# The turned row maxima of an attention kernel move from the maxima's PSUM ring to the scores' ring

### What does this kernel compute?

```python
q = _apply_rope(q, cos, sin)          # [B, T, 32, 16]
k = _apply_rope(k, cos, sin)          # [B, T, 8, 16], each head repeated for 4 query heads
scores = jnp.einsum('bhtd,bhsd->bhts', q, k) / jnp.sqrt(jnp.float32(hd))
weights = jax.nn.softmax(scores, axis=-1)
out = jnp.einsum('bhts,bhsd->bhtd', weights, v)
```

### What does the change do?

The turned maxima no longer take a place in the ring of two of the maxima but one in the ring of three of the scores, in the order of the ring, behind block `TURN_AT` of each item. The maxima's groups now alternate strictly between their two places. The turn is issued behind the `weigh` of the half step of group 1; before, it was issued ahead of the first product of group 2. The blocks behind the turn wait for other events: the first two for one exponential more than before, the third, whose place the turn had, for the second split of VectorE (`shift_read`).

```diff
-    ENTRIES = GROUPS + 1
+    TURN_AT = (NS - AHEAD) * REP + REP - 1
     RING = 3
...
+        def ring_place(q):
+            return (q + 1 + min((q + BLOCKS - TURN_AT - 1) // BLOCKS, NI - 1)) % RING
+
+        def turn_place(i):
+            return ((i - 1) * (BLOCKS + 1) - (BLOCKS - TURN_AT - 1) if i > 1 else 0) % RING
...
-            def place(r, g):
-                return (r * ENTRIES + g + (1 if g >= SHIFT_AT else 0)) % 2
-            def entry_free(i, r, at):
-                at -= 2
-                if at < 0:
-                    i, at = i - 1, at + ENTRIES
-                if i < 0:
-                    return
-                if at == SHIFT_AT:
-                    if i == 0:
-                        entry_free(i, r, at)
-                    else:
-                        pe.wait_ge(shift_read, i)
-                else:
-                    g = at if at < SHIFT_AT else at - 1
-                    pe.wait_ge(max_scores_read, i * GROUPS + g + 1)
+            def entry_free(i, g):
+                if i * GROUPS + g >= 2:
+                    pe.wait_ge(max_scores_read, i * GROUPS + g - 1)
...
-                ps = ps_m[place(rr, g)]
+                ps = ps_m[g % 2]
...
-            def turn_shift(i, rr):
+            def turn_shift(i):
                 pe.wait_ge(rowmax_ready, i)
-                entry_free(i, rr, SHIFT_AT if i < NI else SHIFT_AT - 2)
-                ps = ps_m[(rr * ENTRIES + SHIFT_AT) % 2]
-                nc.tensor.matmul(ps[0:2 * UNITS, 0, 0:P], rowmax[:, :], identf[:, :], start=True, stop=True)\
+                if i > 1:
+                    pe.wait_ge(probs_ready, (i - 2) * BLOCKS + TURN_AT + 1 - (RING - 1))
+                nc.tensor.matmul(ps_s[turn_place(i)][0:2 * UNITS, 0:P], rowmax[:, :], identf[:, :], start=True, stop=True)\
                     .then_inc(rowmax_turned, 1)

             def maxima(i, rr, n, g, sides):
...
-                if g == SHIFT_AT and FIRST in sides and i > 0:
-                    turn_shift(i, rr)
-                max_scores(i, rr, n, g, sides)
+                if i < NI:
+                    max_scores(i, rr, n, g, sides)
...
             def scores(n, r, s, x, first):
...
-                if q >= RING:
-                    pe.wait_ge(probs_ready, q - RING + 1)
+                last = min((q - TURN_AT - 1) // BLOCKS, NI - 2)
+                since = q - last * BLOCKS - TURN_AT - 1 if last >= 0 else q
+                if since == RING - 1:
+                    pe.wait_ge(shift_read, last + 2)
+                elif q >= RING:
+                    pe.wait_ge(probs_ready, q - RING + 1 + (1 if since < RING - 1 else 0))
...
                         if parts[h] and wi >= 0:
                             weigh(wi, wi % 2, ws, parts[h])
+                        if g == SHIFT_AT - 1 and item <= NI:
+                            turn_shift(item)
...
-                ps, par = ps_m[(rr * ENTRIES + SHIFT_AT) % 2][0:2 * UNITS, 0, 0:P], (rr - 1) % 2
+                ps, par = ps_s[turn_place(i)][0:2 * UNITS, 0:P], (rr - 1) % 2
```

More of the change, by code:

```diff
@@ L529, in max_scores @@
                             pe.wait_ge(q_loaded[r], (n * U // NQ + rr // NQ + 1) * NLOAD * 16)
-                        entry_free(i, rr, g + (1 if g >= SHIFT_AT else 0))
+                        entry_free(i, g)
                     rows = slice(side * SIDE, side * SIDE + SHIFT)
@@ L535, in max_scores @@
                         last.then_inc(max_scores_ready, 1)
-            def turn_shift(i, rr):
+            def turn_shift(i):
                 pe.wait_ge(rowmax_ready, i)
-                entry_free(i, rr, SHIFT_AT if i < NI else SHIFT_AT - 2)
-                ps = ps_m[(rr * ENTRIES + SHIFT_AT) % 2]
-                nc.tensor.matmul(ps[0:2 * UNITS, 0, 0:P], rowmax[:, :], identf[:, :], start=True, stop=True)\
+                if i > 1:
+                    pe.wait_ge(probs_ready, (i - 2) * BLOCKS + TURN_AT + 1 - (RING - 1))
+                nc.tensor.matmul(ps_s[turn_place(i)][0:2 * UNITS, 0:P], rowmax[:, :], identf[:, :], start=True, stop=True)\
                     .then_inc(rowmax_turned, 1)
             def maxima(i, rr, n, g, sides):
-                if i >= NI:
-                    if i == NI and g == SHIFT_AT and FIRST in sides:
-                        turn_shift(i, rr)
-                    return
-                if g == SHIFT_AT and FIRST in sides and i > 0:
-                    turn_shift(i, rr)
-                max_scores(i, rr, n, g, sides)
+                if i < NI:
+                    max_scores(i, rr, n, g, sides)
             def scores(n, r, s, x, first):
@@ L560, in scores @@
                     pe.wait_ge(shift_loaded[r % NQ], (n * U // NQ + r // NQ + 1) * 2 * NSHIFT * 16)
-                if q >= RING:
-                    pe.wait_ge(probs_ready, q - RING + 1)
+                last = min((q - TURN_AT - 1) // BLOCKS, NI - 2)
[4 more added lines that the diff above has]
+                    pe.wait_ge(probs_ready, q - RING + 1 + (1 if since < RING - 1 else 0))
                 rows = slice(side * SIDE, side * SIDE + ROWS)
-                nc.tensor.matmul(ps_s[q % RING][:, :], kT[r // NCH % 2][rows, s * P:(s + 1) * P],
+                nc.tensor.matmul(ps_s[ring_place(q)][:, :], kT[r // NCH % 2][rows, s * P:(s + 1) * P],
                                  qT[r % NQ][rows, x // 2 * CH:(x // 2 + 1) * CH], start=True, stop=True)\
@@ L586, in _ @@
             for g in range(2 * AHEAD):
+                if g == SHIFT_AT:
+                    turn_shift(1)
                 maxima(1, 1, 0, g, SIDES)
@@ L624, in _ @@
                             act.wait_ge(probs_used, i * NS + s - NR + 1)
-                        nc.scalar.activation(probs[s % NR][:, j * CH:(j + 1) * CH], ps_s[q % RING][:, :],
+                        nc.scalar.activation(probs[s % NR][:, j * CH:(j + 1) * CH], ps_s[ring_place(q)][:, :],
                                              ACT.Exp).then_inc(probs_ready, 1)
@@ L635, in row_max @@
                 u, kb = g // KB, g % KB
-                ps = ps_m[(rr * ENTRIES + g + (1 if g >= SHIFT_AT else 0)) % 2]
+                ps = ps_m[g % 2]
                 dve.wait_ge(max_scores_ready, i * GROUPS + g + 1)
```

### What does the profiler show before the change?

One profiled execution on the slowest core, in us unless ns is written; L12 is line 12 of the kernel. 1 busy time (PEld: TensorE's weight loads), 2 busy tenths in 40 slices (PEclk: granted clock), 3 DMA queues, 4 the chain that ended last, 5 costly groups with the idle time before them and its releaser, 6 DMA issues. The chain is left out here.

```text
span 3610.9 us, 72628 instructions
## 1 busy us (share of the span) xinstructions
PE 3444.5 (95%) x28702; PEld 1527.1 (42%) x28703; DVE 3028.4 (84%) x3331; ACT 2578.2 (71%) x4774; POOL 523.1 (14%) x607
## 2 busy tenths in 40 slices
PE   8949999999999999999999999999999989799987
PEld 5623333333333333333333333333333345477764
DVE  4559999999999999999999999999999546555537
ACT  2206888888888888888888888888888945333323
POOL 3340111001000000100010010001000003455540
PEclk9968999999999999999999999999999999899998
DMA  4563011102011110201021010102010066456668
GB/s 136 151 189 92 25 37 30 23 14 57 22 21 41 31 23 20 57 14 23 19 58 23 14 55 21 24 14 57 14 29 29 25 218 225 178 105 112 116 143 219
DMA packets 124885, 244.17 MB, mean 68 GB/s; under 512 B 29728, under 2 KB 33216, under 8 KB 121504
## 3 DMA queue, kind: packets, MB, share of 16 engines
q1 hardware_dynamic: 72864, 118.99, 12.1%
q0 software_dynamic: 37360, 89.41, 10.6%
q10 hardware_dynamic: 14352, 31.46, 2.4%
HBM read 137.18 MB, written 101.52 MB: 66 GB/s over the span
## 5 line engine op out<-in xcount | busy, mean ns | idle before, releaser
L638 DVE TENSOR_REDUCE blockmax<-ps_m 128x2 f32<-128x1024 f32 x2048 | 2494.6, 1225 | 101.4 <-PE ps_m L532 79.5
L625 ACT ACTIVATE probs<-ps_s 128x512 f32<-128x512 f32 x4096 | 2224.2, 596 | 420.9 <-PE ps_s L564 403.7
L532 PE MATMUL ps_m<-kT,qT 48*128 48x512 f32 x4096 | 1491.3, 457 | 52.4 <-DMA qT<-scratch_q_parts 34.2
L564 PE MATMUL ps_s<-qT,kT 50*128 50x512 f32 x4096 | 1522.0, 449 | 18.1 <-ACT probs L625 18.1
L578 PE MATMUL ps_o<-probs,vs 128*32 128x256 f32 x16384 | 1296.5, 391 | 0.0
L564 PEld LDWEIGHTS ps_s<-qT,kT 50*128 50x128 f32 x4096 | 622.1, 185 | 862.1 <-ACT probs L625 800.0
L578 PEld LDWEIGHTS ps_o<-probs,vs 128*32 128x32 f32 x16384 | 329.3, 108 | 736.0 <-ACT probs L625 363.2
L532 PEld LDWEIGHTS ps_m<-kT,qT 48*128 48x128 f32 x4096 | 595.8, 187 | 92.8 <-DVE blockmax L638 55.9
L421 POOL COPY vs<-v_all 128x256 f32<-128x256 f32 x64 | 25.5, 399 | 2195.3 <-PE ps_o L578 2181.3
L1025 PE MATMUL ps_w<-wo,attnT 128*128 128x512 f32 x256 | 126.1, 640 | 13.3 <-DMA gate<-in_gate_wT 13.3
L1431 POOL DMA_INDIRECT scratch_total<-moe_y,moe_entry x72 | 114.2, 1586 | 154.2 <-ACT moe_y L1537 84.7
(11 more groups left out here) (211 smaller groups left out, 2212.1 us busy)
## 6 DMA issues: line engine op xcount, KB each, us to landing
qT<-scratch_q_parts SPq DMA_DIRECT2D x384, 64.0 KB, 2.2
scratch_q_parts<-stage SPq DMA_DIRECT2D x32, 512.0 KB, 6.2
kT<-scratch_k_parts SPq DMA_DIRECT2D x96, 128.0 KB, 4.7
scratch_total<-zero POOLq DMA_DIRECT2D x36, 256.0 KB, 8.6
xt<-in_xT SPq DMA_DIRECT2D x8, 1024.0 KB, 5.3
scratch_attnT<-result SPq DMA_DIRECT2D x256, 32.0 KB
attnT<-scratch_attnT SPq DMA_DIRECT2D x8, 1024.0 KB, 8.9
x<-in_x SPq DMA_DIRECT2D x32, 256.0 KB, 3.5
```

The source lines that it names most:

```text
L532: last = nc.tensor.matmul(ps[:, side, :], qT[r][rows, u * P:(u + 1) * P], kT[kr][rows, kb * CH:(kb + 1) * CH], start=True, stop=True)
L564: nc.tensor.matmul(ps_s[q % RING][:, :], kT[r // NCH % 2][rows, s * P:(s + 1) * P], qT[r % NQ][rows, x // 2 * CH:(x // 2 + 1) * CH], start ...
L625: nc.scalar.activation(probs[s % NR][:, j * CH:(j + 1) * CH], ps_s[q % RING][:, :], ACT.Exp).then_inc(probs_ready, 1)
L638: nc.vector.reduce_max(blockmax[rr % 2][:, :, u, kb], ps[:, :, :], AX.X).then_inc(max_scores_read, 1)
```

### What were the times without the change?

| | before |
|---|---|
| median of 3 executions | 3615.41 us (3603.06 to 3622.43) |
| profiled execution | 3612.7 us, span 3610.9 us |
| TensorE matmul (PE) busy | 3444.5 us, 95% of the span |
| VectorE (DVE) busy | 3028.4 us, 84% |
| ScalarE (ACT) busy | 2578.2 us, 71% |
| row maxima of groups, DVE L638 | 2048 of 1225 ns, 2494.6 us |
| exponentials, ACT L625 | 4096, 2224.2 us |
| scores for the maxima, PE L532 | 4096, 1491.3 us |
| scores, PE L564 | 4096, 1522.0 us |
| weighing, PE L578 | 16384, 1296.5 us |

### Did it help?

The edit saved 1.2% of the run time.

The changed kernel takes 3575.57 us (median of 4 executions, 3574.47 to 3579.44) against 3618.92 us of before on the same chip (3603.06 to 3624.29, 4 executions): ratio 0.9882, interval 0.986 to 0.9903, 43 us faster.

A forecast was written before the change was run, and what follows sets the result against it. TensorE and VectorE, both nearly full, were taken to pace groups at 1.24 us; 0.87 - 0.39 = 0.48 us per item, less nothing or a tenth, about 0.44 over 62 items, gives 27 us: 3588 us, range 3573 to 3610.

The forecast's parts named there:

- An item pays 1.16 us beside its groups, 0.87 of it at the turn.: Attention: items come 40.84 us apart against 39.68 for 32 groups; the step over the turn takes 2.11 us, not 1.24.
- The products of group 2 wait until group 1 is reduced; without that wait, what stays is the turn, 0.39 us.: At the turn, in the maxima's ring of two: removing the wait saves 0.87 - 0.39 = 0.48 us per item.
- 0.44 us per item: Forecast net gain of each attention item; over 62 items it gives 27 us.
- VectorE allows it: its idle 0.23 us behind the splits and 0.45 us at the item's end can go, as the second comes from TensorE's lost lead.: VectorE, at the turn and item's end: 0.68 us idle leaves room; TensorE leaves the turn without a lead.
- The third score block's wait for the second split adds nothing or a tenth.: TensorE behind the turn: split done at 1015.19, TensorE there at about 1015.37, so nothing or a tenth is added.
- The fear that ScalarE would starve: Scores' ring, one place lent out, holds TensorE for VectorE's split: some 0.3 us more per item, 3634 us; slower 0.06.

### Why the kernel became faster by more than forecast, and by another mechanism

Forecast were 3588 us (3573 to 3610), from 27 us less; measured were 3575.6 us, 43 less. The direction was right, the place in the program too, the mechanism only in part. That the time lies inside the range owes something to luck: the forecast priced the place alone, and with the place alone the kernel takes 3610.0 us, the very end of the range.

Time of one item, in us, by what was altered:

| turn issued | in the maxima's ring | in the scores' ring | maxima's ring, reductions halved | scores' ring, reductions halved |
|---|---|---|---|---|
| inside the next half step, within a pair | 40.77 (before) | 40.65 | 40.65 | not run |
| between the two pairs | not run | 40.40 | not run | not run |
| behind the weighing | 40.77 | 40.09 (after) | 40.15 (mean of 40.09 and 40.21) | 40.09 |

**The main cause.** The kernel is 43 us faster (3618.9 to 3575.6 us, ratio 0.9882, 0.986 to 0.9903) because each of some 62 attention items is 0.68 us shorter, and this takes two things together. The turn of the row maxima no longer stands between two products that run side by side on different rows of TensorE, nor as a section of its own between half-row products; and the products of the next group no longer wait until VectorE has reduced the group before. The new order of issue alone (the turn behind the weighing, still in the maxima's ring) gave nothing (ratio 1.0, 0.9986 to 1.0013). The new place alone (the turn in the scores' ring, issued where it was before) gave 10.5 us (0.9974, 0.9963 to 0.9985), 0.12 us per item. Given the new place, the new order is worth 0.56 us per item: 0.25 us for keeping the pair together and 0.31 us for standing next to the weighing, which uses all 128 rows as the turn does. The two parts hide each other, since either of them, the turn inside the pair or the wait, breaks the same pair of products: with both there they overlap, with one gone the other still holds TensorE.

**"An item pays 1.16 us beside its groups, 0.87 of it at the turn."** Right. The gain came from this step of 2.11 us, which is now 1.44 us.

**"The products of group 2 wait until group 1 is reduced; without that wait, what stays is the turn, 0.39 us."** This is the step that failed, twice. TensorE's rows in the kernel before, behind the turn at 1014.17, show both the wait and the lone product:

```profile
1012.50 0.50 PE L564 MATMUL ps_s<-qT,kT 50*128 50x512 f32 x1
1012.51 0.73 PE L532 MATMUL ps_m<-kT,qT 48*128 48x512 f32 x2
...
1013.74 0.50 PE L564 MATMUL ps_s<-qT,kT 50*128 50x512 f32 x1
...
1014.61 0.19 PEld L532 LDWEIGHTS ps_m<-kT,qT 48*128 48x128 f32 x2 [0.33 <-DVE blockmax L638]
1014.62 0.50 PE L532 MATMUL ps_m<-kT,qT 48*128 48x512 f32 x2
```

In the usual step score block and maxima product start together (1012.50 and 1012.51); here the maxima product comes 0.88 us behind. With the place alone changed it still comes 0.75 us behind, the wait gone. The wait was there, but it was not what the 0.87 us were made of: with the turn still inside the pair, removing the wait by another ring or by halving the reductions (each reads half of its columns, the other half of the keys is left out) left 1.98 to 1.99 us of the 2.11, and an item of 40.65 us both times. The forecast gave the order of issue no price, although the score block of 1013.74 us and the turn behind it were in the rows it used. And the turn's price is not its record of 0.39 us: it is 0.20 us behind the weighing, 0.51 us between two pairs and 1.99 - 1.24 = 0.75 us inside a pair. Two errors met: too much credit to the place, no credit to the order. With 0.44 us per item the forecast came to 27 us, 0.68 us give 42. A smaller slip did no harm: a group holds two score blocks and not four (4096 in 2048 groups), and the sum does not use their number.

**"VectorE allows it: its idle 0.23 us behind the splits and 0.45 us at the item's end can go, as the second comes from TensorE's lost lead."** VectorE did allow 0.68 us, but not from there. The 0.23 us went; the 0.45 us stand unchanged in the kernel after, although TensorE loses only 0.20 us at the turn, so its lost lead there was not their cause, and that 0.23 + 0.45 equals the gain is chance. Both engines looked full, after the change as before (busy time by stretch of the kernel after; columns: us, busy time and instructions of PE, PEld, DVE, ACT, POOL, granted clock, DMA share, GB/s):

```profile
277.00:2800.00 2523.00, 2503.56 (x24080) 950.41 (x24078) 2461.91 (x2198) 2194.07 (x4058) 152.39 (x246) 0.99 0.12 33
```

VectorE is busy 2461.91 of 2523 us, 97.6%. But with VectorE's reductions halved in the changed kernel (busy 1436.81 us in the same stretch) an item still took 40.09 us: TensorE sets the pace, and VectorE has little to spare. Every eighth item holds one more VectorE instruction of 0.94 us and is 0.30 us longer, and with halved reductions this excess is gone.

The room comes from records that are longer than the time VectorE needs before it goes on. Two reductions behind the splits of the kernel after:

```profile
1010.19 1.20 DVE L636 TENSOR_REDUCE blockmax<-ps_m 128x2 f32<-128x1024 f32 x1
1011.32 1.20 DVE L636 TENSOR_REDUCE blockmax<-ps_m 128x2 f32<-128x1024 f32 x1
```

Their records are 1.20 us long and their starts 1.13 us apart, against 1.24 us of a group, so VectorE works off its lag in a few groups and waits at the item's end as before, at no cost. The Trainium skill, Perfetto Trace Analysis (Per-engine timelines) says that a VectorE record runs until the write is acknowledged, while the next instruction may begin its prefetch once the first is through the engine; by that, records of back-to-back work overlap, and this trace agrees with the 1.13 against 1.20 us.

**"The third score block's wait for the second split adds nothing or a tenth."** Right: the step behind the turn is 1010.39 - 1009.15 = 1.24 us, and the second split (1009.98, 0.28 us long) ends 0.13 us ahead of that block. The fear that ScalarE would starve did not come true either. Its rows behind the turn in the kernel after:

```profile
1009.68 2.32 ACT L623 ACTIVATE probs<-ps_s 128x512 f32<-128x512 f32 x4 [0.35 <-PE ps_s L557]
...
1012.15 1.09 ACT L623 ACTIVATE probs<-ps_s 128x512 f32<-128x512 f32 x2
```

It idles 0.35 us in front of the first block, does four exponentials without a pause, and is at two per step again at 1012.15.

**What stays open.** Why the crossing costs what it does is only partly shown. Two sections of one pair each take 0.43 us, one section of two pairs 0.67 us, so, if the two add up, a further pair costs 0.24 us and each section, with its crossings in and out, 0.19 us on top (an estimate). The Trainium skill, TensorEngine Tiling (Array Packing), Key Properties, states that a change of the tiling mode, and not a mere change of tile, makes TensorE drain. The trace agrees in sign and place: weight loads idle 0.24 and 0.21 us on both sides of a turn that stands within or between the pairs, as here with the place alone changed:

```profile
1010.39 0.11 PEld L537 LDWEIGHTS ps_s<-identf,rowmax 128*16 128x16 f32 x2 [0.24 <-issue]
...
1010.72 0.19 PEld L527 LDWEIGHTS ps_m<-kT,qT 48*128 48x128 f32 x2 [0.21 <-issue]
```

That the drain is the whole of the 0.31 us was not isolated.

### What carries over to other kernels?

Where small products run side by side on different rows or columns of TensorE, an instruction that uses the whole array belongs next to others that do, not between them: here the same turn cost 0.20, 0.51 or 0.75 us by its neighbours alone. Before an idle time is blamed on a wait, see whether the instruction that waits has lost its partner; try the place and the order separately and together, as two faults at one spot hide each other. And a VectorE that is busy 97.6% of a stretch by its records is not thereby the engine that sets the pace: halve its work and see, and look for a stretch where it has more to do, as the two together tell how much it has to spare.

### What did the runs show of the hardware?

- The price of a small product is set by its neighbours: a turn of 128 x 16 (records of 0.38 or 0.39 us) added 0.20 us behind a weighing on all rows, 0.51 us between half-row pairs, 0.75 us inside one.
- A pair of half-row products costs 0.25 us more when the two run one after the other (40.65 against 40.40 us per item), about what a further pair in a section costs (0.67 - 0.43 us).
- Records of VectorE's reductions overlap when the work is ready: 1.20 us long, 1.13 us apart.
- In the profiled executions of the kernels before and after, the attention's opening at a granted clock of 0.50 lasted unequally long (first item 43.73 against 51.34 us), which moved a profiled span by 7.6 us. The distance of two like instructions inside the steady part was the better measure of a change of this size.
